# A graph layer on one core: one-hots made by one VectorE comparison, one matmul per lane row, fewer waits

## Chip, core and metric

The kernel runs on 1 core of one Trainium2 chip. The metric is device microseconds (us) of one execution; lower is better. The kernel is written engine by engine: each engine has its own list of instructions, and semaphores order them.

## What is computed

Two graph layers over N = 3125 nodes with 128 features and E = 103125 edges, sorted by destination. The first is a transformer convolution with 4 heads of 32, followed by an output product, layer norm, a multilayer perceptron and a second norm:

```python
alpha = jnp.sum(q[dst] * k[src], axis=-1) / np.sqrt(C)
m = jax.ops.segment_max(alpha, dst, num_segments=N)
e = jnp.exp(alpha - m[dst])
z = jax.ops.segment_sum(e, dst, num_segments=N)
msg = (e / z[dst])[:, :, None] * v[src]
out = jax.ops.segment_sum(msg, dst, num_segments=N)
```

The second layer computes per-edge weights from an embedding of the edge length with two silu layers, multiplies them with gathered node features and edge directions (scalar and vector channels), sums by destination, and multiplies the sums by output weights. After each layer the input is added and a layer norm taken. All is float32.

## The kernel before

**Units.** 128 edges are a tile, 4 tiles a group (QT = 4), 202 groups (NQ). There are two passes over the groups, one per layer, with a dense part between them that works through the nodes in 8 chunks.

**Gathers.** In both passes GpSimd issues one indirect DMA per tile, which fetches the rows of the tile's sources: `kv_tab` (256 numbers a row) in pass one, line 476, and `up_tab` (128 numbers) in pass two, line 490. The rows go to a ring of 16 groups. In pass one the slot of group q - 16 is free when VectorE has made that group's `msg`; in pass two when VectorE has used its rows.

**Pass one, per group.** SyncE loads the destinations relative to the tile's first one (`rel`) and four windows of 128 rows of `q_tab`. ScalarE makes the turned one-hots `hotT` (lines 757 and 759), and TensorE picks the queries with them (`queries`, line 524). VectorE multiplies the queries with the gathered keys (`product`, line 1029) and sums per head (`scores`, line 1039). Scores of up to 8 groups form a batch, which lies on 128 lanes (4 heads of 32 tiles). When a batch is whole, a chain of 7 steps computes the softmax over destinations that run on from tile to tile: TensorE turns the scores, VectorE scans along lanes (maxima, then sums), TensorE brings the lane ends into one row, VectorE scans that row, TensorE brings the results back to the lanes (steps 2 and 5, lines 569 to 572), and VectorE scans again. ScalarE copies the small results out of PSUM in between (`tile_max`, `states`, `tile_sum`, `sum_states`). Two steps are placed in each of the 4 slots after the batch ends.

Twelve slots after its product, or fewer at the end, a group is weighed: VectorE multiplies the gathered values with the probabilities (`weigh`, line 1048, output `msg`). ScalarE makes the group's one-hots `hots` of destinations, 128 edges by 128 window columns for each of 4 tiles: four Squares of (column + `nrel`) with a bias per edge (line 742), then one Relu of 1 - square over all four (line 745). TensorE multiplies `msg` with the one-hots (`sums`, line 533), and VectorE adds the four results into `acc` at the windows' first nodes (`add_tile`, line 1065).

The order is written out by hand: every engine runs through the slots q, and in a slot of VectorE stand `weigh`, the first add, `product`, the first chain step, two adds, `scores`, the last add, the second chain step. Slots 198 and 200 and those from 202 on weigh two groups. ScalarE's slot has the first chain step, the one-hots of the groups weighed in the next slot, the second chain step and `hotT` of group q + 3.

**Between the passes.** After the last add VectorE forms `convs` (line 1213); the dense part and the writing of `up_tab` follow, and then the gathers of pass two.

**Pass two, per group.** TensorE computes the edge weights; VectorE makes the messages `MA` and `MB` (lines 1348 to 1369); ScalarE makes the one-hots by the same two functions; TensorE sums (`sum_quad`, line 706, 8 products per group); VectorE adds the four tiles of the group before (`add2`, line 1333). The final product and norm follow the last add.

Of the kernel before, what the change touches and what calls it, by code (L numbers as in the profile page):

```python
# [14 lines left out]
P = 128  # L15
# [12 lines left out]
QT = 4  # L28
# [113 lines left out]
def build(nc, a, out):  # L142
    with ExitStack() as ctx:  # L143
# [47 lines left out]
        sum_fw = sb("sum_fw", [P, H * HS])  # L191
        sum_bw = sb("sum_bw", [P, H * HS + 2])
        row_fw = sb("row_fw", [P, H * HS])
        row_bw = sb("row_bw", [P, H * HS + 2])
        ends = sb("ends", [P, 2, 2, H * HS], I32)
        row_same = sb("row_same", [P, 2, H * HS])
# [21 lines left out]
        def wt(off, n=P):  # L218
# [58 lines left out]
            sem("rel_ready"), sem("r_ready"), sem("r_out"), sem("emb_sq"), sem("emb_ready"), sem("pad_ready"))  # L277
        rel_out, res_ready, row_sum = sem("rel_out"), sem("res_ready"), sem("row_sum")
# [47 lines left out]
        def gathers_to(q):  # L326
            return 16 * sum(len(real_tiles(i)) for i in range(q % RING, q + 1, RING))

# [167 lines left out]
        def _(pe):  # L496
# [21 lines left out]
            def queries(q):  # L518
                pe.wait_ge(hotT_ready, q + 1)
                pe.wait_ge(q_in[q % 4], 16 * (QT + 1) * (q // 4 + 1))  # L520
# [28 lines left out]
            def chain(b, step):  # L549
# [12 lines left out]
                if step in (2, 5):  # L562
                    pe.wait_ge(row_ready, 4 * b + (2 if step == 2 else 4))
                    if step == 5:
                        pe.wait_ge(ratio_ready, 3 * b + 3)
                    from_fw, from_bw = (row_fw, row_bw) if step == 2 else (sum_fw, sum_bw)
                    for h in range(H):
                        lanes = ps[BT * h:BT * (h + 1), bank, :]
                        pe.matmul(lanes[:, 3 * P:3 * P + 1], from_fw[0:1, HS * h:HS * h + BT], one, start=True, stop=True)
                        mm = pe.matmul(lanes[:, 3 * P + 1:3 * P + 2], from_bw[0:1, HS * h + 2:HS * h + 2 + BT], one, start=True, stop=True)  # L570
                        if step == 5:
                            mm = pe.matmul(lanes[:, 3 * P + 2:3 * P + 3], ratio[0:1, 1, h:h + 1].to_broadcast([1, C]), one, start=True, stop=True)
                    mm.then_inc(back_mm, 1)
# [100 lines left out]
            def hidden1(n):  # L674
                pe.wait_ge(e_in[n % 2], 32 * (n // 2 + 1))
                if n:
                    pe.wait_ge(h1_sb, n)
                pe.matmul(ps[:, 0, :], weights[0:2 * NB, W_M0:W_M0 + P], embb[0:2 * NB, n % 2, :], start=True, stop=True).then_inc(h1_mm, 1)  # L678

            def hidden2(n):  # L680
                pe.wait_ge(h1_sb, n + 1)
                if n:
                    pe.wait_ge(h2_sb, n)
                pe.matmul(ps[:, 1, :], wt(W_M1), h1s[:, n % 2, :], start=True, stop=True).then_inc(h2_mm, 1)  # L684

            def edge_weights(q):
                pe.wait_ge(h2_sb, q // 2 + 1)
# [51 lines left out]
        def _(act):  # L739
# [7 lines left out]
            def make_hots(q):  # L747
                if q >= HOTS:
# [767 lines left out]
```

## Time and profile before

| | |
|---|---|
| Timed runs | 2239.34 us median of 3 (2235.7 to 2239.66) |
| Profiled execution, its own time | 2236.87 us |
| Span of its instructions | 2235.1 us |
| Mean granted TensorE clock | 0.837 |
| Busy, share of the span | PE 76%, DVE 75%, POOL 69%, ACT 57% |
| Pass one | about 27 to 1097 us |
| Dense part | about 1097 to 1191 us |
| Pass two and the final part | 1191 to 2235 us |

PE is TensorE's matmuls, PEld its weight loads, DVE is VectorE, ACT ScalarE, POOL GpSimd, SP SyncE. Lines L476 and so on are lines of the kernel before. A busy share is an average over stages with different limits. In a row of the timeline "x2" means that two like instructions stand in it. "Idle before" is the time for which the engine had nothing to run, and the arrow names what ended it; "issue" is a wait for nothing that the profile shows. A float32 matmul shows as two matmul rows.

### The profile page before, as it was taken

How to read it: one execution, taken by the hardware profiler on the slowest of the kernel's cores; microseconds unless marked ns; L12 is line 12 of the kernel's file. 1: busy time of each engine (PE TensorE's matmuls, PEld its weight loads, DVE VectorE, ACT ScalarE, POOL GpSimd, SP SyncE). 2: the span in 40 equal slices, each digit the busy share in tenths (PEclk: the TensorE clock that was granted, in tenths of full speed). 3: DMA queues.
4: the chain of work that ended last, by engine and by line, in shares of the span. 5: the costliest groups of instructions: out<-in, count | busy, mean ns of one | idle time of the engine just before them, and what ended most of it. 6: DMA issues, size and time to landing. Idle time of an engine off the chain costs nothing. (4 is left out here: it accounts for less than half of the span.)

```text
span 2235.1 us, 37370 instructions
## 1 busy us (share of the span) xinstructions
PE 1697.2 (76%) x9706; PEld 1296.8 (58%) x9706; DVE 1665.1 (75%) x4970; ACT 1263.0 (57%) x3058; POOL 1543.4 (69%) x1617
## 2 busy tenths in 40 slices
PE   4476766677666676766588888888888888888886
PEld 4455655566566565655465665655655656555655
DVE  3867877777777777768686777777777777777776
ACT  1476766667667676676465454454455444454444
POOL 4777777777777777775015777777777777777772
PEclk7677777767666776766698999999999999999998
DMA  8787776776667666674001222222222222222221
GB/s 268 216 244 207 207 197 181 198 193 196 190 182 206 190 192 196 182 198 138 1 21 50 56 56 57 57 57 56 57 56 57 57 57 56 57 56 56 57 57 51
DMA packets 242944, 271.84 MB, mean 122 GB/s; under 512 B 46236, under 2 KB 201970, under 8 KB 242220
## 3 DMA queue, kind: packets, MB, share of 16 engines
q0 software_dynamic: 64480, 158.57, 25.9%
q1 hardware_dynamic: 178252, 110.87, 17.4%
q8 instruction: 80, 1.31, 0.2%
q14 instruction: 132, 1.08, 0.2%
HBM read 257.11 MB, written 12.15 MB: 120 GB/s over the span
## 5 line engine op out<-in xcount | busy, mean ns | idle before, releaser
L476 POOL DMA_INDIRECT rows<-kv_tab,src_col x806 | 773.5, 960 | 271.6 <-issue 266.8
L490 POOL DMA_INDIRECT rows<-up_tab,src_col x806 | 764.0, 948 | 264.8 <-issue 245.3
L706 PE MATMUL ps<-hotT,rows 128*128 128x128 f32 x3232 | 428.9, 288 | 124.2 <-DVE rows L1369 124.1
L706 PEld LDWEIGHTS ps<-hotT,rows 128*128 128x128 f32 x3232 | 391.8, 198 | 200.0 <-DVE rows L1369 199.3
L524 PE MATMUL ps<-qwin,hotT 128*128 128x128 f32 x1616 | 323.1, 366 | 142.1 <-ACT hotT L759 78.4
L524 PEld LDWEIGHTS ps<-qwin,hotT 128*128 128x128 f32 x1616 | 293.2, 272 | 162.2 <-ACT hotT L759 87.9
L533 PE MATMUL ps<-hots,msg 128*128 128x128 f32 x1616 | 327.3, 367 | 71.2 <-DVE msg L1048 58.4
L533 PEld LDWEIGHTS ps<-hots,msg 128*128 128x128 f32 x1616 | 286.2, 267 | 107.2 <-DVE msg L1048 94.5
L1333 DVE TENSOR_TENSOR acc<-acc,ps 128x256 f32 x808 | 330.6, 409 | 3.9 <-PE ps L706 2.7
L1348 DVE TENSOR_TENSOR rows<-rows,yvec 128x384 f32<-128x384 f32 x202 | 115.2, 570 | 241.2 <-DMA rows<-up_tab,src_col 241.2
L1029 DVE TENSOR_TENSOR work<-ps,rows 128x512 f32<-128x512 f32 x202 | 138.4, 685 | 179.0 <-issue 113.8
L1065 DVE TENSOR_TENSOR acc<-acc,ps 128x128 f32 x808 | 226.9, 281 | 54.4 <-PE ps L533 12.0
L742 ACT ACTIVATE hotT<-consts,nrel 128x128 f32<-128x128 f32 x808 | 255.5, 389 | 6.3 <-PE ps L706 6.3
L742 ACT ACTIVATE hots<-consts,nrel 128x128 f32<-128x128 f32 x808 | 255.5, 386 | 3.7 <-PE ps L533 3.7
L757 ACT ACTIVATE hotT<-rel,consts 128x512 f32<-128x512 bf16 x202 | 144.1, 713 | 167.6 <-DMA qwin<-q_tab 167.0
L695 PE MATMUL ps<-weights,rows 128*128 128x256 f32 x808 | 229.4, 407 | 0.0
L899 ACT ACTIVATE rows<-ps,vecs 128x512 f32<-128x512 f32 x101 | 69.4, 687 | 262.8 <-PE ps L678 262.8
L905 ACT ACTIVATE rows<-ps,vecs 128x512 f32<-128x512 f32 x101 | 69.4, 687 | 237.6 <-PE ps L684 237.6
L695 PEld LDWEIGHTS ps<-weights,rows 128*128 128x128 f32 x808 | 137.4, 190 | 98.2 <-issue 87.6
L1039 DVE TENSOR_REDUCE alpha<-work 128x16 f32<-128x512 f32 x202 | 137.5, 681 | 0.9 <-issue 0.5
L1048 DVE TENSOR_TENSOR msg<-rows,ps 128x512 f32<-128x512 f32 x202 | 136.3, 676 | 0.0
L745 ACT ACTIVATE hotT<-hotT 128x512 f32<-128x512 f32 x202 | 127.3, 630 | 6.4
(169 smaller groups left out, 2087.9 us busy)
## 6 DMA issues: line engine op xcount, KB each, us to landing
qwin<-q_tab SPq DMA_DIRECT2D x808, 64.0 KB
rel<-rel_far SPq DMA_DIRECT2D x202, 128.0 KB
rows<-kv_tab,src_col POOLq DMA_INDIRECT x806
rows<-up_tab,src_col POOLq DMA_INDIRECT x806
rows<-emb_rows SPq DMA_DIRECT2D x202, 16.0 KB
weights<-r_far SPq DMA_DIRECT2D x25, 128.0 KB
emb_rows<-weights SPq DMA_DIRECT2D x25, 128.0 KB
kv_tab<-rows SPq DMA_DIRECT2D x12, 256.0 KB, 2.8
```

Of the source, the lines that this page charges most:

```text
L476: nc.gpsimd.indirect_dma_start(kvr[:, q % RING, k, :], None, kv_tab, bass.IndirectOffsetOnAxis(src_col[:, t:t + 1].bitcast(U32), 0)).then_ ...
L490: nc.gpsimd.indirect_dma_start(upr[:, q % RING, k, :], None, up_tab, bass.IndirectOffsetOnAxis(src_col[:, t:t + 1].bitcast(U32), 0)).then_ ...
L524: mm = pe.matmul(ps[:, 1 + q % 2, k * P:(k + 1) * P], hotT[:, q % TURNS, k, :], qwin[:, q % 4, k, :], start=True, stop=True)
L533: mm = pe.matmul(ps[:, 4 + j % SUMS, k * P:(k + 1) * P], msg0[:, j % 3, k, :], hot_of[:, j % HOTS, k, :], start=True, stop=True)
L695: mm = pe.matmul(to[:, k], h2s[:, u, (2 * half + k) * P:(2 * half + k + 1) * P], wt(W_M2, 2 * P).rearrange("p (s f) -> p s f", s=2), start ...
L706: mm = pe.matmul(ps[:, 4 + 2 * (q % 2) + k // 2, (2 * (k % 2) + m) * P:(2 * (k % 2) + m + 1) * P], left[:, q % 2, k, :], hot2[:, q % 2, k, ...
L742: op = nc.scalar.activation(to[:, k, :], iota, ACT.Square, bias=nrel[:, q * QT + k:q * QT + k + 1])
L757: nc.scalar.activation(to, rel[:, q % RELS, :], ACT.Square, bias=consts[:, K_NEGP:K_NEGP + 1]).then_inc(squareT_ready, 1)
L1029: v.tensor_tensor(work[:, q % 2, :].rearrange("p (t f) -> p t f", t=QT), ps[:, 1 + q % 2, :].rearrange("p (t f) -> p t f", t=QT), kvr[:, q ...
L1039: v.tensor_reduce(to, work[:, q % 2, :].rearrange("p (t h c) -> p t h c", t=QT, h=H), AX.X, ALU.add).then_inc(score_ready, 1)
L1065: v.tensor_tensor(to, to, ps[:, 4 + j % SUMS, k * P:(k + 1) * P], ALU.add).then_inc(acc_step, 1)
L1333: v.tensor_tensor(to, to, ps[:, 4 + 2 * (q % 2) + k // 2, (k % 2) * 256:(k % 2) * 256 + 256] .rearrange("p (m f) -> p m f", m=2), ALU.add) ...
```

## The change

Four edits.

- VectorE makes the one-hots of pass one by one scalar_tensor_tensor per group: (`nrel` times -1) compared with the column numbers, 128x512, both inputs in SBUF. They stand at the end of the slot ahead of `weigh`, where ScalarE's stood. ScalarE makes those of pass two as before.
- Before steps 2 and 5 of the chain VectorE copies the two scanned rows into `lane_rows` with the lanes in order (256 numbers on one partition), so that TensorE brings each row back to the 128 lanes by one matmul instead of one per head: 2 instead of 8 in step 2, 3 instead of 12 in step 5. The third row, the ratio, is written 32 times per head by the product that computes it.
- Waits that are implied by others are left out, on TensorE (`queries`, `hidden1`, `hidden2`, `edge_weights`), ScalarE (`silu1`, `silu2`) and VectorE (`scores` and `weigh` wait for the chain at the first group of a batch only).
- `add2` waits for all four tiles of a group before its first add, not for two before the first and two before the third.

```diff
+        sum_rows = sb("sum_rows", [P, 2 * H * HS + 8])
+        sum_fw, sum_bw = sum_rows[:, 0:H * HS], sum_rows[:, H * HS + 2:2 * H * HS + 4]
+        max_rows = sb("max_rows", [P, 2 * H * HS + 8])
+        row_fw, row_bw = max_rows[:, 0:H * HS], max_rows[:, H * HS + 2:2 * H * HS + 4]
+        lane_rows = sb("lane_rows", [P, 3, P])
...
+        def to_lanes(rows_of):
+            return rows_of[0:1, :].rearrange("p (k w) -> p k w", k=2)[:, :, 0:H * HS].rearrange("p k (h t) -> p k h t", h=H)[:, :, :, 0:BT]
...
             def queries(q):
                 pe.wait_ge(hotT_ready, q + 1)
-                pe.wait_ge(q_in[q % 4], 16 * (QT + 1) * (q // 4 + 1))
...
                 if step in (2, 5):
-                    pe.wait_ge(row_ready, 4 * b + (2 if step == 2 else 4))
+                    pe.wait_ge(lane_rows_ready, 2 * b + (1 if step == 2 else 2))
                     if step == 5:
                         pe.wait_ge(ratio_ready, 3 * b + 3)
-                    from_fw, from_bw = (row_fw, row_bw) if step == 2 else (sum_fw, sum_bw)
-                    for h in range(H):
-                        lanes = ps[BT * h:BT * (h + 1), bank, :]
-                        pe.matmul(lanes[:, 3 * P:3 * P + 1], from_fw[0:1, HS * h:HS * h + BT], one, start=True, stop=True)
-                        mm = pe.matmul(lanes[:, 3 * P + 1:3 * P + 2], from_bw[0:1, HS * h + 2:HS * h + 2 + BT], one, start=True, stop=True)
-                        if step == 5:
-                            mm = pe.matmul(lanes[:, 3 * P + 2:3 * P + 3], ratio[0:1, 1, h:h + 1].to_broadcast([1, C]), one, start=True, stop=True)
+                    for k in range(2 if step == 2 else 3):
+                        mm = pe.matmul(ps[:, bank, 3 * P + k:3 * P + k + 1], lane_rows[0:1, k, :], one, start=True, stop=True)
                     mm.then_inc(back_mm, 1)
...
-            def make_hots(q):
-                if q >= HOTS:
-                    act.wait_ge(sum_ready, q - HOTS + 1)
-                one_hots(q, hot_of[:, q % HOTS], q + 1, hot_ready)
...
+            def equal_numbers(q, to, ready):
+                v.scalar_tensor_tensor(out=to, in0=nrel[:, q * QT:(q + 1) * QT].unsqueeze(2).to_broadcast([P, QT, P]), scalar=-1.0,
+                                       in1=iota.unsqueeze(1).to_broadcast([P, QT, P]), op0=ALU.mult, op1=ALU.is_equal).then_inc(ready, 1)
+
+            def make_hots(q):
+                if q >= HOTS:
+                    dve.wait_ge(sum_ready, q - HOTS + 1)
+                equal_numbers(q, hot_of[:, q % HOTS], hot_ready)
...
             def weigh(j):
-                dve.wait_ge(probs_mm, b + 1)
+                if j == STARTS[b]:
+                    dve.wait_ge(probs_mm, b + 1)
...
                     dve.wait_ge(row_ready, 4 * b + 2)
+                    v.tensor_copy(lane_rows[0:1, 0:2, :].rearrange("p k (h t) -> p k h t", h=H), to_lanes(max_rows)).then_inc(lane_rows_ready, 1)
...
                     dve.wait_ge(row_ready, 4 * b + 4)
+                    v.tensor_copy(lane_rows[0:1, 0:2, :].rearrange("p k (h t) -> p k h t", h=H), to_lanes(sum_rows)).then_inc(lane_rows_ready, 1)
...
-                    v.tensor_tensor(ratio[0:1, 1, :], ratio[0:1, 0, :], first_sums, ALU.mult).then_inc(ratio_ready, 1)
+                    v.tensor_tensor(lane_rows[0:1, 2, :].rearrange("p (h c) -> p h c", h=H), ratio[0:1, 0, :].unsqueeze(2).to_broadcast([1, H, C]),
+                                    first_sums.unsqueeze(2).to_broadcast([1, H, C]), ALU.mult).then_inc(ratio_ready, 1)
...
                 for step in steps[1:]:
                     chain(b, step)
+                for j in weighed(q + 1):
+                    make_hots(j)
...
             def add2(q, k, base):
                 t = QT * q + k
-                if k % 2 == 0:
-                    dve.wait_ge(sum2_ready, t + 2)
+                if k == 0:
+                    dve.wait_ge(sum2_ready, t + QT)
```

## Rows read from the trace of the kernel before

**Rows 1.** The chain that ended last, as shares of the span by engine.

```profile
POOL 34%; issue 11%; DVE 1%; PE 1%; ACT 0%; DMA 0%; POOLq 0%; ACTq 0%; DVEq 0%
```

**Rows 2.** Groups by line: busy us, mean ns | idle before, its releasers.

```profile
L476 POOL DMA_INDIRECT rows<-kv_tab,src_col x806 | 773.5, 960 | 271.6 <-issue 266.8 <-DVE msg L1048 4.9
L490 POOL DMA_INDIRECT rows<-up_tab,src_col x806 | 764.0, 948 | 264.8 <-issue 245.3 <-DMA up_tab<-exb 19.5
```

**Rows 3.** Timeline, the last gather of pass one: start, us, instruction [idle before].

```profile
1044.67 0.94 POOL L476 DMA_INDIRECT rows<-kv_tab,src_col  x1 [0.30 <-issue]
```

**Rows 4.** Windows: stretch, its length, busy us of PE, PEld, DVE, ACT, POOL (instructions), clock, DMA.

```profile
200.00:1040.00 840.00, 570.52 (x3672) 500.85 (x3670) 637.64 (x1770) 572.71 (x1404) 636.76 (x668) 0.71 0.69 194
1009.00:1098.00 89.00, 56.85 (x371) 49.04 (x371) 72.11 (x216) 50.57 (x141) 27.77 (x30) 0.62 0.26 75
...
1191.00:2200.00 1009.00, 885.78 (x4602) 595.90 (x4603) 765.32 (x2398) 499.69 (x1208) 763.65 (x806) 0.98 0.22 57
```

**Rows 5.** GpSimd's waits: total us, times, longest.

```profile
POOL rows L476 <- DVE msg L1048: 4.9, 16, 0.3
```

**Rows 6.** VectorE's waits from 200 to 1040 us: total us, times, longest.

```profile
DVE work L1029 <- issue: 113.8, 56, 4.0
DVE work L1029 <- DMA rows<-kv_tab,src_col: 32.0, 20, 5.0
```

**Rows 7.** Timeline of VectorE, the end of pass one.

```profile
1009.15 0.69 DVE L1029 TENSOR_TENSOR work<-ps,rows 128x512 f32<-128x512 f32 x1 [5.05 <-DMA rows<-kv_tab,src_col]
...
1046.11 0.42 DVE L1122 TENSOR_TENSOR_SCAN sum_fw<-row_same,tile_sum 1x132 f32<-1x132 f32 x1 [2.60 <-ACT tile_sum L796]
...
1068.10 0.42 DVE L1093 TENSOR_TENSOR_SCAN row_fw<-row_masks,tile_max 1x132 f32<-1x132 f32 x1 [3.04 <-issue]
...
1087.87 1.58 DVE L1065 TENSOR_TENSOR acc<-acc,ps 128x128 f32 x4 [0.85 <-PE ps L533]
...
1097.67 0.89 DVE L1213 TENSOR_TENSOR rows<-acc,xT 128x128 f32<-128x128 f32 x2
```

**Rows 8.** Groups by line: ScalarE's squares for the one-hots of pass one.

```profile
L742 ACT ACTIVATE hots<-consts,nrel 128x128 f32<-128x128 f32 x808 | 255.5, 386 | 3.7 <-PE ps L533 3.7
```

**Rows 9.** Single lines of VectorE: min/median/max ns, first and last start, form.

```profile
L975 DVE SCALAR_TENSOR_TENSOR acc<-acc x1: 1001/1001/1001, 32.7 to 32.7; 128x808 f32<-128x808 f32 x1
...
L998 DVE SCALAR_TENSOR_TENSOR yvec<-yvec,acc x2: 1420/1420/1420, 83.9 to 92.8; 128x1212 f32<-128x1212 f32 x2
```

**Rows 10.** Timeline of VectorE, one slot without chain steps and waits.

```profile
146.46 0.68 DVE L1048 TENSOR_TENSOR msg<-rows,ps 128x512 f32<-128x512 f32 x1
147.06 0.28 DVE L1065 TENSOR_TENSOR acc<-acc,ps 128x128 f32 x1
...
149.27 0.68 DVE L1048 TENSOR_TENSOR msg<-rows,ps 128x512 f32<-128x512 f32 x1
```

**Rows 11.** Timeline, `msg` of group 15 and the first gather of group 31.

```profile
184.88 0.68 DVE L1048 TENSOR_TENSOR msg<-rows,ps 128x512 f32<-128x512 f32 x1
...
187.50 0.95 POOL L476 DMA_INDIRECT rows<-kv_tab,src_col  x1 [0.30 <-issue]
```

**Rows 12.** VectorE's waits from 105 to 240 us: total us, times, longest.

```profile
DVE ps L1103 <- ACT states L787: 9.0, 2, 5.2
DVE acc L1065 <- PE ps L533: 7.1, 7, 1.6
```

**Rows 13.** Groups by line: instructions of VectorE on one partition.

```profile
L1083 DVE TENSOR_SCALAR row_masks<-row_same 1x264 f32<-1x264 f32 x26 | 8.6, 330 | 0.0
...
L1131 DVE TENSOR_TENSOR ratio<-ratio,tile_sum 1x4 f32<-1x4 f32 x26 | 4.0, 153 | 0.9
```

**Rows 14.** Timeline, sums and adds at the end of pass two.

```profile
2198.03 3.62 PE L706 MATMUL ps<-hotT,rows 128*128 128x128 f32 x16 [1.65 <-DVE rows L1369]
...
2200.30 0.41 DVE L1333 TENSOR_TENSOR acc<-acc,ps 128x256 f32 x1
...
2206.91 2.67 PE L706 MATMUL ps<-hotT,rows 128*128 128x128 f32 x16 [1.91 <-DVE rows L1369]
```

More of the change, by code:

```diff
@@ L190, in build @@
         tile_sum = sb("tile_sum", [P, 2, H * HS])
[L191 to L194, printed above, removed]
+        sum_rows = sb("sum_rows", [P, 2 * H * HS + 8])
+        sum_fw, sum_bw = sum_rows[:, 0:H * HS], sum_rows[:, H * HS + 2:2 * H * HS + 4]
+        max_rows = sb("max_rows", [P, 2 * H * HS + 8])
+        row_fw, row_bw = max_rows[:, 0:H * HS], max_rows[:, H * HS + 2:2 * H * HS + 4]
         ends = sb("ends", [P, 2, 2, H * HS], I32)
+        lane_rows = sb("lane_rows", [P, 3, P])
         row_same = sb("row_same", [P, 2, H * HS])
@@ L277, in build @@
             sem("rel_ready"), sem("r_ready"), sem("r_out"), sem("emb_sq"), sem("emb_ready"), sem("pad_ready"))
+        lane_rows_ready = sem("lane_rows_ready")
         rel_out, res_ready, row_sum = sem("rel_out"), sem("res_ready"), sem("row_sum")
@@ L675, in hidden1 @@
                 pe.wait_ge(e_in[n % 2], 32 * (n // 2 + 1))
-                if n:
-                    pe.wait_ge(h1_sb, n)
                 pe.matmul(ps[:, 0, :], weights[0:2 * NB, W_M0:W_M0 + P], embb[0:2 * NB, n % 2, :], start=True, stop=True).then_inc(h1_mm, 1)
@@ L681, in hidden2 @@
                 pe.wait_ge(h1_sb, n + 1)
-                if n:
-                    pe.wait_ge(h2_sb, n)
                 pe.matmul(ps[:, 1, :], wt(W_M1), h1s[:, n % 2, :], start=True, stop=True).then_inc(h2_mm, 1)
             def edge_weights(q):
-                pe.wait_ge(h2_sb, q // 2 + 1)
+                if q % 2 == 0:
+                    pe.wait_ge(h2_sb, q // 2 + 1)
                 if q >= 2:
@@ L807, in _ @@
                     chain(b, step)
-                for j in weighed(q + 1):
-                    make_hots(j)
                 for step in steps[1:]:
@@ L896, in silu1 @@
                 act.wait_ge(h1_mm, n + 1)
-                if n >= 2:
-                    act.wait_ge(h2_mm, n - 1)
                 nc.scalar.activation(h1s[:, n % 2, :], ps[:, 0, :], ACT.Silu, bias=vec(V_MB0)).then_inc(h1_sb, 1)
@@ L902, in silu2 @@
                 act.wait_ge(h2_mm, n + 1)
-                if n >= 2:
-                    act.wait_ge(w_mm, 2 * n - 2)
                 nc.scalar.activation(h2s[:, n % 2, :], ps[:, 1, :], ACT.Silu, bias=vec(V_MB1)).then_inc(h2_sb, 1)
@@ L916, in _ @@
                         act.wait_ge(sum2_ready, QT * (q - 1))
-                    one_hots(q, hot2[:, q % 2], NQ + q + 1, hot2_ready)
+                    one_hots(q, hot2[:, q % 2], q + 1, hot2_ready)
             def final_root(j):
@@ L1035, in scores @@
                 dve.wait_ge(prod_ready, q + 1)
-                if b >= 2:
+                if b >= 2 and q == STARTS[b]:
                     dve.wait_ge(scr_mm, b - 1)
```

## The prediction

> **What bounds the kernel now.** I read the chain of waits first. Followed back from the end it reaches through pass two, and it is GpSimd's gathers and the gaps between them, with little else [rows 1]. A gather of pass two takes 0.948 us and one of pass one 0.960 us on average, 806 of each [rows 2], and between two gathers stand 0.30 us [rows 3]. 806 times 1.25 us are 1,008 us, and the windows show 806 gathers in the 1,009 us of pass two and 668 in the 840 us from 200 to 1040, 1.25 and 1.26 us each [rows 4]. So pass one is bound as pass two is. A gather of pass one moves twice the bytes of one of pass two; as the pace is the same, the issue sets it, not the transfer. The waits of GpSimd come next: it waited 16 times for VectorE's `msg` before a gather of pass one, 0.3 us at the most, which is the usual gap [rows 5]. So the ring of 16 groups never held it. The windows give the other engines: in 200 to 1040 us VectorE is busy 638 of 840 us, ScalarE 573, TensorE 571 at a granted clock of 0.71 (a mix of 1.2 and 2.4 GHz) [rows 4]. VectorE's own waits there say what it waits for: its product waits for gathered rows, 113.8 us shown as issue and 32.0 us as the gather [rows 6]. 145.8 us over 168 groups are 0.87 us per group of 5.0 us. That is the cover under which the change can put work.
>
> Two places have no cover. One is the end of pass one: product 192 starts at 1009.15 us after a last wait of 5.05 us for rows, and from there to the first `convs` at 1097.67 us [rows 7] VectorE is busy 72.1 of 89 us [rows 4]; the last gather ends at 1045.6 us [rows 3], so 52 us of that lie behind it, and the dense part and pass two stand behind VectorE. The other is the end of pass two, behind the last gather.
>
> **The change, part by part.** *The one-hots.* ScalarE loses four squares of 0.386 us and one relu per group in pass one [rows 8], over 1.5 us. ScalarE does not set the end, so this by itself gives nothing. VectorE gains one comparison of 128x512 per group. No such instruction is in the trace; the nearest are two scalar_tensor_tensor with both inputs in SBUF and a constant scalar: 1.001 us for 808 elements and 1.420 us for 1212 [rows 9]. Their slope is 1.037 ns per element, so 512 take 0.69 us. VectorE's instructions overlap: `msg`, 0.68 us long, is followed after 0.60 us by an independent add [rows 10], so I take 0.61 us per comparison, with 0.69 as the upper bound of what this form shows.
>
> The Trainium skill (Vector Engine (DVE) Microarchitecture Reference, Points that are easy to get wrong) says that a scalar_tensor_tensor with two non-bf16 SBUF sources runs at half throughput; that would make the comparison some 1.2 us by an estimate from it. The two rows here are at full rate, so the sum does not use it, but it is a rival below.
>
> *Under the cover* (groups up to 191): 0.61 us plus the chain's additions (below, 0.08 us per group) is 0.69 us, under 0.87 us. The work that hides it is the wait for rows. So the gathers stay back to back and pass one costs GpSimd the same. Where the chain steps stand, VectorE runs late for a few groups and catches up on the others: a group without chain steps takes it 2.81 us when nothing is awaited [rows 10], 3.4 us afterwards, against 5.0 us. Without the cover, the price would be the whole excess: (comparison + 0.08 - 0.87) us for each of some 170 groups.
>
> *The start.* VectorE is behind until about 240 us. The closest point is the first gather of group 31 at 187.50 us, while `msg` of group 15, which frees its slot, ends at 185.56 us [rows 11]: 1.9 us of slack. By then 16 comparisons (9.8 us) and three chains (1.9 us) are added, 11.7 us. But VectorE stands idle in this stretch too, 9.0 us for ScalarE's `states` (ScalarE is itself held by query windows not yet landed) and 7.1 us for the sums on TensorE [rows 12], and a later VectorE waits less for both. Bounds: 0 if these absorb it, 9.8 us if none of it is absorbed. The idle time is larger than the addition, so I take 0.5 us.
>
> *The end of pass one.* From product 192 on every comparison stands on VectorE's chain: groups 181 to 201, 21 of them, by the order of slots in the code (the comparison of group j is put one slot ahead of its `weigh`). 21 x 0.61 = 12.8 us (14.5 at 0.69). The chain's additions for the last three batches, 1.9 us. Against this, waits that they fill: a comparison stands ahead of the 2.60 us wait for `tile_sum`, and two ahead of the wait for sums that ends at 1087.87 us after 0.85 us [rows 7]; the 3.04 us wait for the lane ends has its comparisons behind it and keeps its length. I take 1.7 us off: 13 us. Bounds: 0 if VectorE's 16.9 us idle [rows 4] took all of it, 16.4 us if it took none.
>
> *One product per lane row.* The 20 small matmuls of steps 2 and 5 per batch become 5; TensorE gets back under 1 us per batch, and VectorE was not waiting there (the scans behind `states` and `sum_states` start at once in the last batch), so nothing comes of it. VectorE pays two copies of 256 elements on one partition and a product of 128 instead of 4 elements per batch. One-partition rows of 264 and of 4 elements take 0.330 and 0.153 us [rows 13]; after overlap I take 0.25 us per copy and 0.13 us for the wider product, 0.63 us per batch or 0.08 us per group.
>
> *Fewer waits.* Those removed are implied by others, so nothing starts earlier. One is moved: the first add of a group in pass two now waits for the whole group's sums, not half. In the steady part that is hidden by VectorE's wait for rows and by a ring of 16. At the end it is not: the add at 2200.30 us would wait for the sums that started at 2198.03 and take 3.62 us, 1.4 us; the next group repeats part of it, and behind the last sums (2206.91 us, 2.67 us long) four adds stand instead of two [rows 14], 1.0 us. I take 2.5 us (bounds 1.0 and 3.5).
>
> *GpSimd beside a busier VectorE.* The gathers of pass one are 12 ns longer on average than those of pass two [rows 2], 9.7 us in all, and the 250 added instructions might add to this. Bounds 0 and 5 us; VectorE's pass-two work has many instructions with two SBUF inputs as the comparison has, and the gathers there are the shorter ones, so I take 1 us.
>
> The sum: 13 + 2.5 + 0.5 + 1 = 17 us on the profiled execution's 2236.9 us, 2253.9 us. The three timed runs have a median of 2239.3 us, 2.5 us above it; I put the time at 2255 us, 0.7% slower.
>
> **The rivals.** *Not slower.* The end of pass one has 16.9 us of idle VectorE. If ScalarE, free of over 1.5 us per group, and the shorter matmul groups answer the chain so much sooner that the comparisons and copies only fill idle time, the 14.7 us cost nothing and the time is 2237 to 2243 us. Against it: the three waits named come to 6.5 us, the other 10 us are short gaps between the adds, and only one long wait has a comparison ahead of it. It decides if the waits there shrink by over 10 us. Chance 0.17.
>
> *VectorE becomes the bound of pass one.* From 0.79 us per comparison on (0.87 less 0.08), or some 0.9 us as the other waits shrink, it outruns the cover. At 1.14 us (half rate: 0.61 + 512 x 1.037 ns), the excess is 0.35 us in each of 170 groups, 60 us, and the end costs 24 us: about 2320 us; at 0.95 us about 2290. Against it are the two rows at full rate; for it, that neither reads a single value 128 times. Chance 0.10.
>
> *The cover is thinner than its average.* VectorE is late at the start and the ring holds GpSimd, or the gathers lengthen beside it: up to 9.8 + 5 + 3 us more, 2266 to 2285 us. For it: the slack of 1.9 us. Chance 0.18. The Trainium skill (SBUF — State Buffer, Who interferes with whom) says that VectorE instructions with two SBUF inputs contend with GpSimd instructions that read SBUF; by an estimate from it, 0.69 us of blocking in each group would be up to 139 us here. Pass two of this trace, with its shorter gathers, speaks against it [rows 2].
>
> **How the numbers follow.** The forecast has 0.55 with its own range of 2246 to 2266 us; not slower 0.17, thin cover 0.18, VectorE bound 0.10. The range of 2242 to 2285 us leaves out the bound case and most of the not-slower case, about 0.2. Some 0.2% (4.5 us) is what a measurement of this kernel can tell from no change. Of the not-slower case I give 0.05 to faster and 0.12 to the same; slower gets the rest, 0.83.
>
> **What would show it.** In the profile after: 202 comparisons of about 0.69 us on VectorE; gathers of pass one still back to back and ending within 3 us of 1045.6; the product's wait for rows in 200 to 1040 us down from 146 to under 50 us; the first `convs` near 1111 us instead of 1097.7; the last gather near 2214. I am wrong if comparisons take over 0.8 us, if GpSimd waits for `msg` in the steady part, or if the first `convs` moves by less than 8 us.

## The result, and the profile after

The changed kernel takes 2280.1 us (median of 8 runs, 2278.3 to 2290.2) against 2236.8 us of the kernel before beside it: a ratio of 1.0199, 95% interval [1.0183, 1.0215]. That is 43 us more, where 15.7 us over the timed median (17 us in the sum) had been forecast: the right direction, by far too little. The profiled executions are 48.7 us apart (2285.6 and 2236.9 us).

First the groups by line of the profile after (columns as in [rows 2]). They answer to [rows 2, 8]:

```profile
L481 POOL DMA_INDIRECT rows<-kv_tab,src_col x806 | 799.9, 992 | 274.2 <-issue 271.6 <-DVE msg L1043 2.7
L495 POOL DMA_INDIRECT rows<-up_tab,src_col x806 | 769.5, 955 | 266.2 <-issue 241.1 <-DMA up_tab<-exb 20.9 <-DVE rows L1362 4.3
...
L1333 DVE TENSOR_TENSOR acc<-acc,ps 128x256 f32 x808 | 331.2, 410 | 52.2 <-PE ps L702 51.3 <-issue 0.3
...
L1027 DVE SCALAR_TENSOR_TENSOR hots<-nrel,consts 128x512 f32<-128x512 f32 x202 | 137.0, 680 | 0.0
```

The comparison (L1027) has the length that was forecast, 680 ns. The gathers of pass one (L481) have not kept theirs: 992 ns on average instead of 960, 26.4 us over 806. GpSimd waited for `msg` once, 2.7 us. Those of pass two went from 948 to 955 ns, 5.5 us.

The windows of the profile after (columns as in [rows 4]):

```profile
200.00:1040.00 840.00, 573.49 (x2927) 500.55 (x2928) 722.89 (x1904) 262.42 (x532) 642.85 (x648) 0.70 0.68 188
```

VectorE went from 638 to 723 busy us of 840, so it is not the bound. In these 840 us GpSimd issued 648 gathers instead of 668, with more busy time. VectorE's wait for rows in the same stretch (columns as in [rows 6]) fell from 145.8 to 74.1 us:

```profile
DVE work L1014 <- issue: 71.5, 48, 3.8
...
DVE work L1014 <- DMA rows<-kv_tab,src_col: 2.6, 5, 0.9
```

To cut the time into stretches, four rows of the timelines of GpSimd and VectorE after: the last gather of pass one, the first `convs`, the first and the last gather of pass two.

```profile
1073.68 0.95 POOL L481 DMA_INDIRECT rows<-kv_tab,src_col  x1 [0.30 <-issue]
...
1138.17 0.89 DVE L1213 TENSOR_TENSOR rows<-acc,xT 128x128 f32<-128x128 f32 x2
...
1232.84 0.95 POOL L495 DMA_INDIRECT rows<-up_tab,src_col  x1 [20.86 <-DMA up_tab<-exb]
...
2246.67 0.94 POOL L495 DMA_INDIRECT rows<-up_tab,src_col  x1 [0.30 <-issue]
```

The kernel before, for the two marks that [rows 3, 7] do not hold:

```profile
1190.99 0.95 POOL L490 DMA_INDIRECT rows<-up_tab,src_col  x1 [19.50 <-DMA up_tab<-exb]
...
2199.39 0.94 POOL L490 DMA_INDIRECT rows<-up_tab,src_col  x1 [0.30 <-issue]
```

| stretch | before | after | more |
|---|---|---|---|
| to the end of the last gather of pass one | 1045.6 | 1074.6 | 29.0 |
| from there to the first `convs` | 52.1 | 63.5 | 11.5 |
| from there to the first gather of pass two | 93.3 | 94.7 | 1.3 |
| gathers of pass two | 1009.3 | 1014.8 | 5.4 |
| from the last gather to the end of the span | 34.7 | 36.2 | 1.4 |

The end of pass one cost 11.5 us (13 was forecast). The 29 us come ahead of it, where the cover was to hide everything: 26.4 us are longer gathers, 2.6 us more idle time of GpSimd ahead of them (274.2 against 271.6 us).

**Which gathers grew.** Of the 806, 667 still take 0.94 to 0.96 us; 139 took longer (47 in the kernel before). The timelines of the two engines in the profile after show one:

```profile
567.35 0.95 POOL L481 DMA_INDIRECT rows<-kv_tab,src_col  x1 [0.30 <-issue]
568.60 1.45 POOL L481 DMA_INDIRECT rows<-kv_tab,src_col  x1 [0.30 <-issue]
```

```profile
568.54 0.68 DVE L1027 SCALAR_TENSOR_TENSOR hots<-nrel,consts 128x512 f32<-128x512 f32 x1
569.15 0.68 DVE L1043 TENSOR_TENSOR msg<-rows,ps 128x512 f32<-128x512 f32 x1
```

The comparison runs from 568.54 to 569.22. The gather begins at 568.60, while it runs, and ends 0.83 us after the comparison has ended, instead of 0.95 us after its own start: it was held. Of the long gathers 80 end so, 0.81 to 0.83 us behind the end of a comparison, and these are 25.5 us too long together.

Which instructions hold shows when every instruction of VectorE is laid over the gathers' starts. Counted are those that began at least 0.06 us ahead of a start and ended at least 0.2 us behind it, in the trace after:

| VectorE instruction | matrices read | across a start | held the gather |
|---|---|---|---|
| comparison L1027, pass one | two from SBUF | 64 | 64 |
| product L1014, pass one | one SBUF, one PSUM | 94 | 0 |
| `msg` L1043, pass one | one SBUF, one PSUM | 47 | 0 |
| `scores` L1024, pass one (tensor_reduce) | one from SBUF | 98 | 0 |
| L1137 of the chain, pass one (reciprocal) | one from SBUF | 20 | 0 |
| L1348 and L1369, pass two | two from SBUF | 22 | 22 |
| `add2` L1333, pass two | one SBUF, one PSUM | 65 | 0 |

The other instructions of pass one that read two matrices from SBUF, scans and row additions, lay across 51 more starts and held 48; the three left had ended 0.20 us behind the start, where next to nothing is lost (gathers of 0.96 us). Eleven of the 139 end so behind a tensor_scalar or a copy, which read one matrix; E5 comes back to these. The very first gather (1.08 us at 27.03) has no such partner, and its cause stays open. So in this trace holding goes with what an instruction reads, above all with a second matrix from SBUF, and not with a busy VectorE; E2 tests it. The kernel before has the same thing, only seldom, and with an instruction of exactly the comparison's shape and kind of operands (`xb` plus `row_vecs`, both in SBUF, 0.11 us ahead of the gather's start). The two timelines of the kernel before:

```profile
338.56 1.39 POOL L476 DMA_INDIRECT rows<-kv_tab,src_col  x1 [0.31 <-issue]
```

```profile
338.45 0.68 DVE L1006 TENSOR_TENSOR xb<-xb,row_vecs 128x512 f32<-128x512 f32 x1
```

### The profile page after: what moved, and what is told of

It reads as the page before. It is cut to its first block and busy times, and to the rows that moved or that the text cites. A ratio compares the mean times of both kernels' runs of the same rounds, so it can differ in the third digit from the quotient of the medians.

```text
span 2283.8 us, 34017 instructions
## 1 busy us (share of the span) xinstructions
PE 1721.3 (75%) x8926; PEld 1309.9 (57%) x8926; DVE 1803.6 (79%) x5224; ACT 905.5 (40%) x2048; POOL 1575.2 (69%) x1617
## 5 line engine op out<-in xcount | busy, mean ns | idle before, releaser
L481 POOL DMA_INDIRECT rows<-kv_tab,src_col x806 | 799.9, 992 | 274.2 <-issue 271.6
L495 POOL DMA_INDIRECT rows<-up_tab,src_col x806 | 769.5, 955 | 266.2 <-issue 241.1
L702 PE MATMUL ps<-hotT,rows 128*128 128x128 f32 x3232 | 424.2, 286 | 131.8 <-DVE rows L1369 131.8
L702 PEld LDWEIGHTS ps<-hotT,rows 128*128 128x128 f32 x3232 | 385.4, 195 | 212.4 <-DVE rows L1369 212.3
L537 PE MATMUL ps<-hots,msg 128*128 128x128 f32 x1616 | 322.7, 363 | 142.1 <-DVE msg L1043 141.7
L537 PEld LDWEIGHTS ps<-hots,msg 128*128 128x128 f32 x1616 | 279.8, 261 | 183.4 <-DVE msg L1043 182.8
L1333 DVE TENSOR_TENSOR acc<-acc,ps 128x256 f32 x808 | 331.2, 410 | 52.2 <-PE ps L702 51.3
L528 PEld LDWEIGHTS ps<-qwin,hotT 128*128 128x128 f32 x1616 | 293.7, 272 | 119.8 <-ACT hotT L750 63.2
L1348 DVE TENSOR_TENSOR rows<-rows,yvec 128x384 f32<-128x384 f32 x202 | 115.2, 570 | 194.6 <-DMA rows<-up_tab,src_col 194.0
L1014 DVE TENSOR_TENSOR work<-ps,rows 128x512 f32<-128x512 f32 x202 | 137.8, 682 | 101.6 <-issue 73.3
L1024 DVE TENSOR_REDUCE alpha<-work 128x16 f32<-128x512 f32 x202 | 137.4, 680 | 0.4
L1027 DVE SCALAR_TENSOR_TENSOR hots<-nrel,consts 128x512 f32<-128x512 f32 x202 | 137.0, 680 | 0.0
L1043 DVE TENSOR_TENSOR msg<-rows,ps 128x512 f32<-128x512 f32 x202 | 136.4, 675 | 0.0
```

The costliest lines, as they stand in the source:

```text
L481: nc.gpsimd.indirect_dma_start(kvr[:, q % RING, k, :], None, kv_tab, bass.IndirectOffsetOnAxis(src_col[:, t:t + 1].bitcast(U32), 0)).then_ ...
L495: nc.gpsimd.indirect_dma_start(upr[:, q % RING, k, :], None, up_tab, bass.IndirectOffsetOnAxis(src_col[:, t:t + 1].bitcast(U32), 0)).then_ ...
L528: mm = pe.matmul(ps[:, 1 + q % 2, k * P:(k + 1) * P], hotT[:, q % TURNS, k, :], qwin[:, q % 4, k, :], start=True, stop=True)
L537: mm = pe.matmul(ps[:, 4 + j % SUMS, k * P:(k + 1) * P], msg0[:, j % 3, k, :], hot_of[:, j % HOTS, k, :], start=True, stop=True)
L702: mm = pe.matmul(ps[:, 4 + 2 * (q % 2) + k // 2, (2 * (k % 2) + m) * P:(2 * (k % 2) + m + 1) * P], left[:, q % 2, k, :], hot2[:, q % 2, k, ...
L1014: v.tensor_tensor(work[:, q % 2, :].rearrange("p (t f) -> p t f", t=QT), ps[:, 1 + q % 2, :].rearrange("p (t f) -> p t f", t=QT), kvr[:, q ...
```

## The experiments

The theory as I first put it: a VectorE instruction that reads SBUF alone and is under way when a gather begins holds that gather until it has ended (that it takes two matrices came out later, with E5 and the table above). The rivals: VectorE is simply busier, or another part of the change does it. Ratios are to the kernel before on the same chip. All runs in one table first; "held" counts the gathers held by a comparison and what they lost, by the rule just shown; stretches as above, all in us.

| run | ratio, 95% interval | gathers of pass one, sum | held | last gather to `convs` | gathers of pass two, sum | behind the last gather |
|---|---|---|---|---|---|---|
| before | 1 | 773.5 | | 52.1 | 764.0 | 34.7 |
| after | 1.0199 [1.0183, 1.0215] | 799.9 | 80, 25.5 | 63.5 | 769.5 | 36.2 |
| E1 | 1.0034 [1.0023, 1.0044] | 773.8 | none | 53.1 | 785.5 | 39.3 |
| E2 | 1.0105 [1.0090, 1.0119] | 780.4 | 15, 4.8 | 63.2 | 783.6 | 38.4 |
| E3 | 1.0136 [1.0121, 1.0152] | 796.5 | 75, 21.5 | 61.5 | 782.5 | 33.3 |
| E4 | 1.0168 [1.0152, 1.0184] | 793.3 | 67, 18.8 | 61.9 | 782.3 | 34.3 |
| E5 | 1.0152 [1.0136, 1.0167] | 778.9 | 60, 5.3 | 67.4 | 771.5 | 40.5 |
| E6 | 1.0185 [1.0170, 1.0201] | 792.0 | 57, 18.6 | 62.8 | 774.7 | 37.1 |
| E7 | 1.0016 [1.0008, 1.0025] | 773.9 | 3, 0.6 | 53.7 | 765.8 | 36.2 |
| E8 | 1.0017 [1.0008, 1.0026] | 775.9 | none | 50.3 | 767.1 | 32.5 |
| E9 | single run | 776.5 | none | 50.7 | 767.0 | 34.7 |
| E10 | 1.0139 [1.0123, 1.0155] | 793.3 | 72, 19.6 | 52.8 | 768.3 | 38.2 |
| E11 | 1.0188 [1.0175, 1.0201] | 800.9 | 76, 24.4 | 61.8 | 767.5 | 38.5 |
| E12 | 1.0155 [1.0142, 1.0169] | 800.6 | 86, 27.3 | 60.6 | 764.8 | 34.7 |

E1 to E4 ran on one chip (kernel before there: 2254.5 us), E5, E6, E8 and E9 on another (2239.9 us), E7 and E10 to E12 on a third (2238.2 us). The sums and counts are of one profiled execution each. The pass one of the changed kernel stands unaltered in four of them (after, E4, E11, E12), with 793.3 to 800.9 us and 67 to 86 held, so a difference of under some 8 us between two sums shows nothing by itself.

**E1. One-hots back on ScalarE, the rest of the change kept.**

```diff
 (ScalarE)
+            def make_hots(q):
+                if q >= HOTS:
+                    act.wait_ge(sum_ready, q - HOTS + 1)
+                one_hots(q, hot_of[:, q % HOTS], q + 1, hot_ready)
...
+                for j in weighed(q + 1):
+                    make_hots(j)
 (VectorE)
-                for j in weighed(q + 1):
-                    make_hots(j)
```

> The changed kernel with the one-hots of pass one back on ScalarE; the lane rows and the fewer waits stay. Theory 'held gather': a VectorE instruction that reads SBUF alone and is under way when a gather begins holds that gather until it has ended, and in the changed kernel 80 of the 202 comparisons did so for 25.5 us. Then the gathers of pass one fall from 800 us in total to 774 (mean 0.960 us), the last one ends near 1046 us, and the time is 2241 to 2247 us: that of before, 2 us for the copies and 4 to 8 us for pass two. Rival 'the rest of the change': the copies of the lane rows (two more SBUF-only instructions per batch) or the changed order of the chain lengthen the gathers; then they stay over 785 us and the time stays over 2255 us.

Measured 2262.0 us, 7.5 us over the kernel before of that chip, inside the 6 to 10 us that the theory had put on top of the kernel before; the last gather of pass one ended at 1047.5 us. The groups by line:

```profile
L481 POOL DMA_INDIRECT rows<-kv_tab,src_col x806 | 773.8, 960 | 273.2 <-issue 268.1 <-DVE msg L1050 5.1
```

So neither the copies nor the removed waits lengthen gathers of pass one; the comparison does.

**E2. The numbers 0 to 127 in PSUM.**

```diff
             def equal_numbers(q, to, ready):
+                numbers = ps[:, 7, 3 * P:4 * P] if IN_PS[0] <= q < IN_PS[1] else iota
+                if q == IN_PS[0]:
+                    dve.wait_ge(skip_sb, len(fours))
+                    v.tensor_copy(ps[:, 7, 3 * P:4 * P], iota).then_inc(iota_ready, 1)
+                    dve.wait_ge(iota_ready, 1)
...
-                                       in1=iota.unsqueeze(1)...
+                                       in1=numbers.unsqueeze(1)...
```

> The changed kernel, but the comparison of groups 40 to 184 reads the numbers 0 to 127 from a copy in PSUM instead of SBUF; same instruction, same place, same length. Theory 'held gather': with one operand in PSUM, as VectorE's product and msg have, it holds no gather. 141 of the 181 comparisons that run while gathers are issued no longer hold one, 25.5 us x 141/181 = 20 us: gathers of pass one 780 us in total, time 20 us under the changed kernel's, near 2260 us; the end of pass one keeps its 11 us. Rival 'busy VectorE': the gathers lengthen because VectorE is busier and writes 256 KB more to SBUF per group; then where the numbers are read from does not matter, the gathers stay at 800 us and the time at 2280 us.

Measured 780.4 us of gathers and a ratio 0.94 points (21 us) under the changed kernel's, which ran on another chip. On its own chip E4, whose comparisons all read SBUF, had 793.3 us of gathers and took 14.5 us more. The two forms of the comparison, groups by line:

```profile
L1034 DVE SCALAR_TENSOR_TENSOR hots<-nrel,ps 128x512 f32<-128x512 f32 x145 | 97.8, 675 | 0.0
...
L1034 DVE SCALAR_TENSOR_TENSOR hots<-nrel,consts 128x512 f32<-128x512 f32 x57 | 38.4, 681 | 0.0
```

Same length, same work; VectorE was even busier (739.8 us in 200 to 1040). The timelines of both engines:

```profile
550.40 0.95 POOL L483 DMA_INDIRECT rows<-kv_tab,src_col  x1 [0.30 <-issue]
```

```profile
550.36 0.68 DVE L1034 SCALAR_TENSOR_TENSOR hots<-nrel,ps 128x512 f32<-128x512 f32 x1
```

A gather begins 0.04 us into the comparison and is not held; the SBUF form, 0.06 us ahead of a gather, cost 0.5 us above. Counted over the run as in the table above: 45 comparisons with the operand in PSUM ran across a start and held none; 12 with both in SBUF did, and held all 12. This settles it against "busy VectorE".

**E3. The comparison alone, on the kernel before.**

```diff
 (ScalarE)
-                for j in weighed(q + 1):
-                    make_hots(j)
 (VectorE, with equal_numbers and make_hots of the change)
+                for j in weighed(q + 1):
+                    make_hots(j)
```

> The kernel before with the comparison on VectorE and nothing else of the change. Theory 'held gather': the comparison alone carries pass one's loss, so gathers of pass one total about 798 us, the first convs starts near 1136 us (before 1097.67), pass two is as before (764 us), and the time is 35 to 40 us over before, 2272 to 2277 us. Rival 'the rest of the change': without the moved waits and the copies the gathers return to under 785 us and the time to under 2260 us.

Measured 2285.7 against 2254.5 us, 31 us, a little under the expected 35 to 40; 75 gathers were held, for 21.5 us. Gathers 796.5 us, first `convs` at 1130.4 us. The gathers of pass two, expected at 764 us, took 782.5, as in the other three runs of this chip. The comparison carries most of the loss by itself.

**E4. Two sums per wait in pass two.**

```diff
-                if k == 0:
-                    dve.wait_ge(sum2_ready, t + QT)
+                if k % 2 == 0:
+                    dve.wait_ge(sum2_ready, t + 2)
```

> The changed kernel, but the first add of a group in pass two waits for two sums again instead of four. Theory: the longer wait makes VectorE late in the steady part of pass two (52 us of waiting for sums in all, 4 before), so that its SBUF-only products no longer keep step with the gathers and 38 instead of 14 gathers are held. Then the gathers of pass two fall from 769.5 to about 764 us, the tail by 1.4 us, and the time by 6 to 8 us, to 2272 to 2274 us. Rival: the wait is hidden in the steady part and only the tail pays, 1 to 2.5 us: 2278 us.

The ratio is 0.31 points under the changed kernel's, about 7 us, as expected, but across two chips: the gathers of pass two took 782 to 786 us in all four runs of this chip, so the theory's number (764) could not show. E12 repeats it beside E11.

**E5. One matrix from SBUF instead of two.**

```diff
-                v.scalar_tensor_tensor(out=to, in0=nrel[...], scalar=-1.0, in1=iota..., op0=ALU.mult, op1=ALU.is_equal)
+                for k in range(QT):
+                    op = v.tensor_scalar(to[:, k, :], iota, nrel[:, q * QT + k:q * QT + k + 1], 0.0, ALU.add, ALU.is_equal)
```

> The changed kernel, but the comparison of a group is four tensor_scalar of 128x128 (the numbers plus the tile's own value, then equal to zero): one matrix from SBUF each instead of two. Theory A, 'whatever reads SBUF alone holds': a gather that begins under one of the four waits for that one's end only (0.2 us, not 0.68), so some 110 gathers are held by 0.1 us each, 10 to 15 us in all, gathers of pass one 784 to 789 us. Theory B, 'it takes two matrices from SBUF': none is held and they total about 774 us. Rival 'busy VectorE': 800 us or more. VectorE pays about 0.8 us per group instead of 0.61, so the end of pass one grows by 4 us; whether GpSimd then waits for msg is seen in its waits.

Measured 778.9 us of gathers, between A's 784 to 789 and B's 774. 60 gathers were held, by 0.09 us each, 5.3 us in all. Neither theory is right as it stands. Against A speak the tensor_reduce and the reciprocal of the table above, which read SBUF alone and held nothing; against B that a tensor_scalar, with one matrix from SBUF, does hold, though less surely: some 15 times it was itself the longer one (0.31 to 0.34 us instead of 0.27) and the gather kept its 0.95 us. What stands is: two matrices from SBUF hold, one of them moved to PSUM does not, and among instructions with one matrix it depends on the operation.

The size can be estimated from the lengths. A gather is held only if the instruction ends over 0.12 us behind the gather's start (0.95 - 0.83), so a length d holds it for at most d - 0.12, by a chance of (d - 0.12)/1.25, half of that time on average. In the changed kernel 188 comparisons began ahead of the last gather of pass one: 188 x 0.56²/2.5 = 23.6 us for one instruction of 0.68 us (25.5 measured), and 188 x 4 x 0.16²/2.5 = 7.7 us for four of 0.28 us, their median (5.3 measured, as the tensor_scalar sometimes was the longer one).

The time fell less than the gathers: from the last gather to `convs` it took 67.4 us, and GpSimd waited 9.8 us for `msg`, because the four take VectorE longer. For part of this the trace shows a hold the other way. Of the 808 tensor_scalar, 127 began 0.48 to 0.78 us behind the start of a gather, took 0.30 to 0.52 us instead of 0.28 and ended 0.99 to 1.07 us behind that start. The comparison of the changed kernel shows nothing like it: 0.65 to 0.72 us wherever between two gathers it begins.

**E6. The comparison directly behind the product.**

```diff
                     if n == 0 and q < NQ:
                         product(q)
+                    if n == 0:
+                        for i in weighed(q + 1):
+                            make_hots(i)
...
-                for j in weighed(q + 1):
-                    make_hots(j)
```

> The changed kernel with the comparison moved directly behind the product, the instruction that VectorE starts when rows land. Nothing else changes, neither its length nor its operands. Theory 'held gather': what counts is whether a gather begins while the comparison runs; where the product starts on landed rows it begins about 0.4 us ahead of a gather, so the comparison runs from 0.2 to 0.8 us behind a gather's start and holds none. The comparisons that hold fall from 80 to 20 to 50, the gathers of pass one to 780 to 790 us, the time by 10 to 20 us. Rival 'busy VectorE': the place within the group does not matter, 800 us.

Measured 57 held and 792.0 us, where the theory had 20 to 50 and 780 to 790. E4 had 67 and 793.3 with the comparison in its old place, so neither these numbers nor the ratio (1.0185) can be told from the changed kernel's: this move mended nothing. The product waited only 36 times for what shows as issue in 200 to 1040 us; I take it, which is not shown, that elsewhere its start has no fixed place between gathers, so that the comparison meets them as before.

**E8 and E9. Pass two of the kernel before with two products exchanged, and the kernel before again.**

```diff
-                v.tensor_tensor(vyb, vv, y, ALU.mult).then_inc(vy_ready, 1)
                 dve.wait_ge(w_mm, q + 1)
                 v.tensor_tensor(ub[:, b], w[:, :, 32:64], ss, ALU.mult).then_inc(u_ready, 1)
+                v.tensor_tensor(vyb, vv, y, ALU.mult).then_inc(vy_ready, 1)
```

> The kernel before with two instructions of pass two exchanged: behind the wait for rows first the product with the weights in PSUM, then the product of rows and yvec that reads SBUF alone. Theory 'held gather': the SBUF-only product, which begins within 0.1 us of a gather's start and is decided by hundredths of a us, now begins 0.2 us behind it and holds none. On a chip where the kernel before takes 2254 us (its pass two should have some 60 held gathers, 785 us in all) this gives 14 to 19 us; on one where it takes 2237 us (14 held) 1 to 3 us. Rival 'the order does not matter' or 'the DMA sets that chip's pass two': same time.

> The kernel before, unchanged, for its profile on this chip. Theory: if it takes over 2250 us, its pass one is as in the profile before (773 us of gathers) and its pass two holds 55 to 80 gathers by the SBUF-only product behind the wait for rows (780 to 787 us). Rival: a slower chip is slower all over, the gathers of pass one too.

Both ran on a chip with the short pass two (767.0 us in E9), where the theory had 1 to 3 us to gain. The exchange gained nothing: the gathers took 767.1 us, and the time was 3.5 us over the kernel before (1.0017). The product moved back was to hold none and held 10 gathers; in E9, in its old place, it held 12. What the exchange does on the other chip was not tried, and what E9 was to show, a slow pass two of the kernel before, this chip did not have.

**E11 and E12. The changed kernel, and E4's edit, on one chip.**

> The changed kernel, unchanged, beside the others on one chip, so that they are compared without a change of chip: 1.017 to 1.021 of before, gathers of pass one 795 to 802 us.

> The changed kernel with the first add of pass two waiting for two sums, a second time, on one chip with the changed kernel. Theory from the first look (tail 34 us instead of 36 to 39, VectorE earlier at the rows): 3 to 7 us under the changed kernel of this call, of which 2 to 4 us stand behind the last gather. Rival: no difference beyond 1 us.

2280.2 and 2272.6 us: the wait for four sums costs 7.6 us. 3.8 us of it stand behind the last gather, and 2.7 us are gathers of pass two (32 long ones against 14). VectorE's last adds of pass two in E11:

```profile
2253.59 2.08 DVE L1333 TENSOR_TENSOR acc<-acc,ps 128x256 f32 x4 [3.30 <-PE ps L702]
```

and in E12:

```profile
2246.03 0.97 DVE L1333 TENSOR_TENSOR acc<-acc,ps 128x256 f32 x2 [1.02 <-PE ps L702]
2247.58 0.98 DVE L1333 TENSOR_TENSOR acc<-acc,ps 128x256 f32 x2 [0.58 <-PE ps L702]
```

**E10. The last 21 groups' one-hots on ScalarE.**

```diff
 (VectorE)
                 for j in weighed(q + 1):
-                    make_hots(j)
+                    if j < TAIL:
+                        make_hots(j)
 (ScalarE, with its own make_hots and semaphore; TAIL = 181)
+                for j in weighed(q + 1):
+                    if j >= TAIL:
+                        make_hots(j)
```

> The changed kernel with the one-hots of the last 21 groups (181 to 201) on ScalarE again. Theory: only the end of pass one gains; last gather to first convs 53 to 54 us instead of 63.5, 9 to 10 us off the changed kernel's time, the gathers of pass one stay near 800 us. Rival: the end of pass one is set by TensorE and the chain, and ScalarE's one-hots bring back as much: under 4 us off.

2268.3 against E11's 2280.2 us, 11.9 us less. From the last gather to `convs` it took 9.0 us less, as expected. The sum of the gathers was 7.6 us less, which was not expected, but E4 is as low with the comparisons in place; GpSimd's waits for `msg` took back 3.9 us of it (4.2 against 0.3).

**E7. All three losses mended.** The edits of E2, E4 and E10 together, and

```diff
-SKIPS = [*range(20, 34, 2)]
+IN_PS = (8, TAIL)
+SKIPS = [*range(2, 16, 2)]
```

> The changed kernel with its three losses mended: the comparison of groups 8 to 180 reads the numbers from PSUM (the skip products, which share that bank, come earlier, in slots 2 to 14), the one-hots of groups 181 to 201 are made by ScalarE as before, and the first add of a group in pass two waits for two sums. Theory: gathers of pass one at 774 to 778 us, 52 to 54 us from the last of them to the first convs, tail of pass two as before; time within 5 us of the kernel before. Rival 'something else costs too': more than 8 us over before. It beats the kernel before only if the shorter lane-row work shows, for which no row speaks.

2242.1 us, 3.9 us over the kernel before, ratio 1.0016 [1.0008, 1.0025]. The gathers:

```profile
L485 POOL DMA_INDIRECT rows<-kv_tab,src_col x806 | 773.9, 960 | 275.2 <-issue 268.6 <-DVE msg L1063 6.6
```

43 comparisons from PSUM ran across a gather's start and none held it. The changed kernel of this chip (E11) is 42.0 us over the kernel before, so these edits take back 38.1 us and 3.9 us are left. No version beat the kernel before.

## Why the prediction was wrong

*The step that failed* is "GpSimd beside a busier VectorE": 1 us was taken, with bounds of 0 and 5. The gathers of pass one took 26.4 us longer, and 80 of them were held by the comparison for 25.5 us. With it falls that "pass one costs GpSimd the same"; back to back the gathers did stay. The place is right (gathers lengthened by VectorE), and it was among the rivals, but its bound was not one: it was argued from averages. Pass two has as many VectorE instructions with two SBUF inputs, and its gathers were shorter [rows 2]. But the first of them waits for rows and so starts in step with the gathers: in the kernel before, 182 of 202 began between 0.05 us ahead of a gather's start and 0.15 us behind it, and none of these held it. The comparison waits for nothing and meets gathers at any moment. The row that would have given the price was in the trace, the gather of 1.39 us at 338.56. The mean of 806 gathers, with 47 long ones among them, did not show it.

*A second step that failed*, a smaller one, is "In the steady part that is hidden by VectorE's wait for rows and by a ring of 16", said of the four sums that `add2` waits for and put at nothing. The gathers of pass two took 5.5 us more in the first profile, and in E11 2.7 us more than in E12. L1333 waited 51.3 us for sums (2.7 us in the kernel before), VectorE came later to its rows, out of step, and more gathers were long: 38 against 14.

*The range held by luck.* 2280 us lies inside 2242 to 2285, in the stretch of the rival "the cover is thinner than its average", which names gathers that lengthen. But its terms, 9.8 + 5 + 3 us on 2255, reach 2273 and not 2285, and its 5 us for the gathers were 26.4. None of the three signs of being wrong appeared. What showed the failure was the last gather of pass one, which was to end within 3 us of 1045.6 and ended at 1074.6.

The Trainium skill (SBUF — State Buffer, Who interferes with whom) has the rule that was set aside: a VectorE instruction with two SBUF inputs contends with a GpSimd instruction that reads SBUF, while one with a single SBUF input, outside the modes that use two ports, does not; it counts tensor_scalar among those that can enter such a mode and tensor_reduce on this chip not. The runs agree in each point that they touch: E2, the tensor_reduce with 98 and 0, and E5's tensor_scalar, though no row tells its mode. The estimate of up to 139 us made from it was too high, because only a gather that begins under the comparison is held, and only until its end: 25.5 us.

*The comparison*, 0.69 us forecast: 0.680 measured, and 0.675 with one operand in PSUM (E2). The half-rate rival falls.

*The cover*, as time of VectorE: right. Its wait for rows fell to 74 us (under 50 was forecast) and was not used up. *The start* was given 0.5 us; GpSimd's one wait for `msg`, 2.7 us, stands where the prediction saw the closest point, at the first gather of group 31 (190.83 us).

*The end of pass one*, 13 us: 11.5 measured. E10 gives 9.0 of it to the comparisons of the last groups. What the copies cost there (1.9 forecast) can't be told: E1, which keeps them, has 53.1 us, and the kernel before itself 52.1 on one chip and 50.7 on another.

*The end of pass two*, 2.5 us with bounds of 1.0 and 3.5: 1.4 us in the first profile and 3.8 in E11 against E12.

*The lane rows and the removed waits*: no gain, as forecast (E1, E7).

So the sum had four terms. Three came within some 2 us (11.5 for 13, 1.4 to 3.8 for 2.5, 2.7 for 0.5), the fourth was 25 us too small, and one more, the gathers of pass two, had been put at nothing. With 1.3 us of the dense part they make up the 48.7 us of the profiles.

## What to carry to other kernels

Work put into an engine's idle time can still cost the engine that sets the pace. Before moving it, look for the longest single gathers and ask which VectorE instruction was under way when they began; what it reads and when it starts, not VectorE's share of busy time, sets the price. For a kernel paced by GpSimd's gathers, give each VectorE instruction with two matrices one of them in PSUM where room is, or keep it short, as by the estimate under E5 the cost goes with the square of its length above 0.12 us.

## What was not expected of the hardware

- A held gather is not slowed but stopped: in the median of the 139 it ends 0.82 us behind the end of the instruction that held it.
- Chips differ in pass two, and the trace shows the same effect there. On the chip where the kernel before took 2254.5 us, all four kernels had 782 to 786 us of gathers in pass two. In E1 63 of them were held by the first product behind the wait for rows, for 21.8 us: it began 0.05 to 0.15 us ahead of a gather some 50 times, in the profile of before 6 times. One such pair of E1, in the two timelines:

```profile
1601.90 1.30 POOL L495 DMA_INDIRECT rows<-up_tab,src_col  x1 [0.30 <-issue]
```

```profile
1601.82 0.56 DVE L1353 TENSOR_TENSOR rows<-rows,yvec 128x384 f32<-128x384 f32 x1 [1.50 <-DMA rows<-up_tab,src_col]
```

E3, whose pass two is that of the kernel before, had the same: 59 gathers held by that product, for 20.0 us, against 8 and 2.4 us in the profile of before. The kernel before itself was not profiled on that chip, so that its own 18 us have this cause is likely, not shown, and why the product starts earlier there stays open.
